# Convolution stage of a ConvNeXt-like block with a row recurrence: sums of squares added by GpSimd, per-token means and inverses of x kept in PSUM, loads of x, TensorE's x sums and VectorE's order moved

**Trace summary.** The page is one execution under the profiler, slowest core; times in us unless marked ns, Lnnn a source line. Parts: engine busy times, 40 slices in busy tenths (PEclk is TensorE's granted clock), DMA queues, the critical chain, the costliest instruction groups (busy, mean ns, idle before and its releaser), DMA issues.

```text
span 763.5 us, 13011 instructions
## 1 busy us (share of the span) xinstructions
PE 681.6 (89%) x2939; PEld 399.9 (52%) x2939; DVE 621.4 (81%) x1037; ACT 490.3 (64%) x851; POOL 274.2 (36%) x259
## 2 busy tenths in 40 slices
PE   7719989879996889999999989999899998699992
PEld 5618877768785734444444444444444443465661
DVE  6894489999999678888888688886888878798887
ACT  6414675546563487777777677775777774488872
POOL 1632333233533003232232222322223235019995
PEclk9959999979998899999999999999999999899997
DMA  9984766647775302344444334443444446648995
GB/s 374 387 252 114 187 167 179 164 114 186 197 197 152 111 27 85 108 144 139 135 145 140 126 125 133 144 139 125 125 131 145 139 136 196 241 173 327 417 399 205
DMA packets 76367, 136.08 MB, mean 178 GB/s; under 512 B 14737, under 2 KB 49105, under 8 KB 74785
## 3 DMA queue, kind: packets, MB, share of 16 engines
q1 hardware_dynamic: 69440, 125.59, 49.1%
q0 software_dynamic: 6880, 10.01, 6.1%
HBM read 92.08 MB, written 33.80 MB: 165 GB/s over the span
## 4 chain that ended last, share of the span: by engine, by line
PE 62%; DVE 25%; issue 5%; ACT 3%; DMA 3%; DVEq 0%; POOL 0%; ACTq 0%; SPq 0%; POOLq 0%
PE bank_h L1331 15%; PE bank_o L1363 14%; PE bank_h L1414 9%; PE bank_tw L1356 8%; DVE arena L822 8%; DVE bank_tw L822 4%; DVE field L881 4%; PE bank_o L1257 4%; PE bank_y L1321 4%; PE bank_tw L1313 3%; PE bank_h L1281 3%; DVE field L882 3%; PE bank_h L1283 1%; DMA arena<-field 1%; ACT field L778 1%
## 5 line engine op out<-in xcount | busy, mean ns | idle before, releaser
L600 POOL TENSOR_TENSOR arena<-t_var,half 128x8 f32<-128x8 f32 x64 | 105.6, 1651 | 297.0 <-DVE t_var L1042 297.0
L1281 PE MATMUL bank_h<-field,arena 128*128 (+1 forms) x512 | 142.7, 403 | 39.1 <-DMA arena<-field 23.1
L723 ACT ACTIVATE arena<-bank_h,b_all 128x1024 f32<-128x1024 f32 x128 | 136.6, 1133 | 0.0
L1281 PEld LDWEIGHTS bank_h<-field,arena 128*128 128x128 f32 x512 | 101.3, 201 | 61.7 <-issue 45.8
L1331 PE MATMUL bank_h<-y_t,w_c 64*128 64x512 f32 x512 | 128.0, 618 | 1.4 <-ACT arena L723 1.4
L378 POOL DMA_DIRECT2D arena<-field x128 | 78.5, 618 | 127.7 <-PE bank_h L1283 117.7
L1363 PE MATMUL bank_o<-arena,w_s 128*64 128x512 f32 x512 | 124.0, 605 | 0.3 <-DVE arena L1106 0.3
L660 ACT ACTIVATE field<-bank_h,dwb 128x256 f32 (+1 forms) x128 | 61.8, 483 | 79.3 <-PE bank_h L1283 78.9
L1178 DVE SCALAR_TENSOR_TENSOR bank_h<-field,bn,bank_h 128x256 f32<-128x256 f32 (+1 forms) x188 | 76.9, 459 | 13.1 <-PE bank_h L1414 12.2
L1106 DVE SCALAR_TENSOR_TENSOR arena<-bank_o,cols,arena 128x512 f32<-128x512 f32 x64 | 48.0, 750 | 41.3 <-PE bank_o L1363 40.8
L1283 PE MATMUL bank_h<-arena 96*128 96x256 f32 x256 | 81.0, 399 | 0.0
(11 more groups left out here) (138 smaller groups left out, 945.7 us busy)
## 6 DMA issues: line engine op xcount, KB each, us to landing
arena<-in_taps SPq DMA_DIRECT2D x128, 192.0 KB, 2.7
arena<-in_x_blocks SPq DMA_DIRECT2D x64, 256.0 KB, 2.6
t_dram<-arena SPq DMA_DIRECT2D x64, 256.0 KB, 2.8
arena<-t_dram SPq DMA_DIRECT2D x32, 512.0 KB, 6.3
out<-arena SPq DMA_DIRECT2D x32, 512.0 KB, 4.8
arena<-r_dram SPq DMA_DIRECT2D x120, 128.0 KB, 2.8
arena<-field POOLq DMA_DIRECT2D x128, 73.5 KB, 3.2
field<-in_xa SPq DMA_DIRECT2D x8, 1056.0 KB, 12.1
```

The source lines that it names most:

```text
L600: pool.tensor_tensor(r, t_var[:, (k - 5) % 4, :].rearrange("p (t g) -> p t g", g=2), half[:].rearrange("p (t g) -> p t g", g=2), ALU.pow). ...
L723: nc.scalar.activation(hidden[:, kk % 2, q, :], bank_h[q][:], ACT.Gelu_apprx_tanh, bias=b1_all[:, q:q + 1]).then_inc(gelu_done, 1)
L1281: pe.matmul(conv_out[j], tap_ring[:, j, shift * P:(shift + 1) * P], strips[:, m, c, :, :, shift:shift + R_OUT], start=(shift == 0), stop=F ...
```

**Old kernel.**

| | us |
|---|---|
| median of 3 runs (lowest, highest) | 765.09 (762.46, 766.0) |
| time of the profiled execution | 765.9 |
| its span | 763.5 |
| TensorE busy in the span | 681.6 |
| VectorE busy in the span | 621.4 |
| ScalarE busy in the span | 490.3 |
| GpSimd busy in the span | 274.2 |

**Computes.**

```python
def _ln_c(v, eps=1e-06):          # over the 64 channels of each position
    m = jnp.mean(v, axis=1, keepdims=True)
    s = jnp.var(v, axis=1, keepdims=True)
    return (v - m) / jnp.sqrt(s + eps)

def conv(x):                       # on _ln_c(x)
    y = depthwise 7x7 convolution of x, + dw_b
    y = layer norm of y over channels (eps 1e-5), * ln_g + ln_b
    h = gelu(y @ w1.T + b1)        # 64 -> 256, tanh approximation
    return (h @ w2.T + b2) * ls    # 256 -> 64

def ffn(t):                        # t: (B, 256*64 tokens, 64), on _ln_t(t)
    Wx = batch norm of t @ W.T over all tokens, * gamma + beta
    y_t = sigmoid(Wx_t + y_(t-1) @ V.T)    # scan along the tokens
    return y

x = x + conv(_ln_c(x))
t = to_tokens(x)
t = t + ffn(_ln_t(t))
```

**Modification.**

- The second half of the loads of pair 1 of x (`x_in[2]`, `x_in[3]`) is issued by ScalarE's queue after the first four channels are kept, not by SyncE ahead of the convolution.
- TensorE's 32 x-sum matmuls of pair 1 stand ahead of the first convolved channel, not behind the eighth.
- The sums of squares of the convolution are added by GpSimd in SBUF, four channels at a time, three turns behind the issue of the halo copies, not by VectorE in PSUM.
- The mean and the inverse of the deviation of x, which the norm reads as second operands, lie in PSUM, not in SBUF; VectorE copies the mean there and writes the reciprocal there.
- VectorE's order in the convolution stage is another: norms come earlier, the sums of convolved channels of pair 0 later.

```diff
@@ -149,7 +148,13 @@
         conv_acc = arena[:, conv_acc_at:conv_acc_at + QUAD * 2 * ROWS2].rearrange("p (c n) -> p c n", c=QUAD)
         square_acc_at = conv_acc_at + SQUARES * BOTH
         square_acc = arena[:, square_acc_at:square_acc_at + SQUARES * BOTH].rearrange("p (c q) -> p c q", c=SQUARES)
-        assert square_acc_at + SQUARES * BOTH <= 30 * BLOCK
+        sums = arena[:, square_acc_at:square_acc_at + 2 * 2 * ROWS2].rearrange("p (i n) -> p i n", i=2)
+        squares_at = square_acc_at + SQUARES * BOTH
+        square_total = arena[:, squares_at:squares_at + QUAD * 2 * ROWS2].rearrange("p (c n) -> p c n", c=QUAD)
+        variance_at = squares_at + QUAD * 2 * ROWS2
+        x_mean_at = x_chunk_at + SQUARES * BOTH
+        assert x_mean_at + BOTH <= square2_at and variance_at + BOTH <= 32 * BLOCK + 4 * R_COLS + 8
+        x_mean, x_variance = arena[:, x_mean_at:x_mean_at + BOTH], arena[:, variance_at:variance_at + BOTH]
...
 
-        bank_tw = pb("bank_tw", 1024)
-        bank_t, bank_w = bank_tw[:, 0:512], bank_tw[:, 512:1024]
-        square_total = bank_tw[:].rearrange("p (c n) -> p c n", c=QUAD)
+        bank_t, bank_w = pb("bank_t", 512)[:], pb("bank_w", 512)[:]
         bank_y = pb("bank_y", 512)
         bank_h = [pb("bank_h0", 1024), pb("bank_h1", 1024)]
         bank_o = pb("bank_o", 512)
-        x_sum = [bank[:, 0:BOTH] for bank in (bank_o, bank_y)]
+        x_sum = means = [bank[:, 0:BOTH] for bank in (bank_o, bank_y)]
+        inverses = [bank[:, 0:BOTH] for bank in (bank_t, bank_w)]
...
@@ -393,7 +391,7 @@
 
             for c in range(TAP_RING):
                 load_taps(c, c, c)
-            for k in range(C // LATE_LOAD):
+            for k in range(2):
                 load_x(sp, 1, k * LATE_LOAD, LATE_LOAD, x_in[k])
             with rolled(sp, TAP_RING, C, TAP_RING) as i:
                 for k in range(TAP_RING):
@@ -579,17 +577,26 @@
                     for shift in range(2):
                         halo_copy(pool, side, shift, m, i, k % HALO_RING).then_inc(halo_in[k % HALO_RING], 16)
 
-            for k in range(5):
-                load_halo(0, k * TAP_RING, k)
-            with rolled(pool, 5 * TAP_RING, 14 * TAP_RING, CONV_TURN) as i:
-                for k in range(5, 5 + HALO_RING):
-                    load_halo(0, i + (k - 5) * TAP_RING, k)
-            for k in range(14, 16):
-                load_halo(0, k * TAP_RING, k)
-            with rolled(pool, 0, 15 * TAP_RING, CONV_TURN) as i:
-                for k in range(16, 16 + HALO_RING):
-                    load_halo(1, i + (k - 16) * TAP_RING, k)
-            load_halo(1, 15 * TAP_RING, 31)
+            def add_squares(turn):
+
+                group, quad = divmod(turn, GROUP // QUAD)
+                pool.wait_ge(conv_kept, (turn + 1) * QUAD)
+                kept = square2[:, group % 2, quad * QUAD:(quad + 1) * QUAD, :]
+                if group % GROUPS:
+                    pool.wait_ge(squares_added, turn)
+                    pool.tensor_tensor(square_total, square_total, kept, ALU.add).then_inc(squares_added, 1)
+                elif quad:
+                    if group:
+                        pool.wait_ge(squares_taken, 1)
+                    pool.tensor_tensor(square_total, square2[:, group % 2, 0:QUAD, :], kept, ALU.add).then_inc(
+                        squares_added, 2)
+
+            for turn in range(NP * C // TAP_RING + HALO_RING):
+                if turn < NP * C // TAP_RING:
+                    m, i = divmod(turn * TAP_RING, C)
+                    load_halo(m, i, turn)
+                if turn >= HALO_RING:
+                    add_squares(turn - HALO_RING)
...
@@ -669,10 +676,13 @@
             def keep_conv(m, g, half):
 
                 if past(m * GROUPS + g, 2):
-                    act.wait_ge(conv_summed, g + (m * GROUPS - 1))
+                    act.wait_ge(squares_added, g * 2 + (m * GROUPS - 1) * 2)
                 if g_squares(m, g):
                     for i in (0, CONV_RING):
                         keep_ring(m, g, half, i)
+                        if (g, i) == (0, 0):
+                            for k in range(2, C // LATE_LOAD):
+                                load_x(act, 1, k * LATE_LOAD, LATE_LOAD, x_in[k])
                         square_x(EARLY_SQUARES + 2 * g + i // CONV_RING)
...
                 square_x(n)
@@ -690,7 +700,7 @@
                     act.wait_ge(square_summed, EARLY_SQUARES)
                 keep_conv(0, g, g % 2)
                 if g == GROUPS - 2:
-                    root(1, inverses[1])
+                    root(1, x_variance)
...
@@ -706,7 +716,7 @@
 
             root(2, r_slots[:, 0])
             keep_conv(1, GROUPS - 2, 0)
-            act.wait_ge(conv_summed, NP * GROUPS - 2)
+            act.wait_ge(squares_added, (NP * GROUPS - 2) * 2)
...
-            def inverse(n, ap):
+            def inverse(n, to, ap):
                 dve.wait_ge(std_ready, n + 1)
-                link(dve.reciprocal(ap, ap))
+                link(dve.reciprocal(to, ap))
+
+            def keep_mean(m):
+                link(dve.tensor_scalar(means[m], x_mean, 1.0, None, ALU.mult))
...
@@ -887,44 +899,15 @@
             def conv_at(m, g, c):
                 return inner[:, m, g * GROUP + c:g * GROUP + c + QUAD, :, 0:ROWS2].rearrange("p c b t -> p (c b) t")
 
-            def sum_conv(m, g, start=0, end=GROUP):
-
-                dve.wait_ge(conv_kept, m * C + g * GROUP + end)
-
-                def kept(i, c):
-                    if i:
-                        return by_batch(square2[:, g % 2, c:c + QUAD, :])
-                    return conv_at(m, g, c)
-
-                acc = [by_batch(conv_acc), by_batch(square_total)]
-                quads = list(range(start, end, QUAD))
-                kinds = (0, 1) if m else (1,)
-                if g == 0:
-                    for i in kinds:
-                        last = add(acc[i], kept(i, 0), kept(i, QUAD))
-                else:
-                    for c in quads:
-                        for i in kinds:
-                            last = add(acc[i], acc[i], kept(i, c))
-                            if (c, i) != (quads[-1], 1):
-                                last.then_inc(conv_added, 1)
-                                links_added[0] += 1
-                            if c != quads[-1] and i == 1:
-                                dve.wait_ge(conv_added, links_added[0])
-                if end == GROUP:
-                    last.then_inc(conv_summed, 1)
-                    dve.wait_ge(conv_summed, m * GROUPS + g + 1)
-                else:
-                    link(last)
-
-            def sum_first_conv(g):
-
-                acc = by_batch(y_acc)
-                if g == 0:
-                    link(add(acc, conv_at(0, g, 0), conv_at(0, g, QUAD)))
-                else:
-                    link(add(acc, acc, conv_at(0, g, 0)))
-                    link(add(acc, acc, conv_at(0, g, QUAD)))
+            def sum_conv(m, g, quads=(0, 1)):
+
+                acc = by_batch(conv_acc if m else y_acc)
+                for quad in quads:
+                    dve.wait_ge(conv_kept, m * C + g * GROUP + (quad + 1) * QUAD)
+                    if g:
+                        link(add(acc, acc, conv_at(m, g, quad * QUAD)))
+                    elif quad:
+                        link(add(acc, conv_at(m, g, 0), conv_at(m, g, QUAD)))
...
             dve.wait_ge(x_summed, 1)
-            link(add(sum1, sum1, x_sum[0]))
-            link(dve.tensor_scalar(sum1, sum1, 1.0 / C, None, ALU.mult))
-            variance(means[0], inverses[0], inverses[0], EPS_CHANNEL, scratch1)
-            inverse(0, inverses[0])
+            link(add(x_mean, x_mean, x_sum[0]))
+            link(dve.tensor_scalar(x_mean, x_mean, 1.0 / C, None, ALU.mult))
+            variance(x_mean, x_variance, x_variance, EPS_CHANNEL, scratch1)
+            keep_mean(0)
+            inverse(0, inverses[0], x_variance)
...
@@ -974,47 +958,45 @@
             for n in range(PIECES, EARLY_SQUARES):
                 sum_x2(n)
             scale_weights()
-            for g in range(6):
-                sum_conv(0, g)
-                if g + 3 < GROUPS:
-                    norm_x(0, g + 3)
-                for n in range(EARLY_SQUARES + 2 * g, EARLY_SQUARES + 2 * g + 2):
-                    sum_x2(n)
-                if g >= 2:
-                    sum_x(ON_TENSOR[1] + 12 * (g - 2), ON_TENSOR[1] + 12 * (g - 1))
-            variance(means[1], inverses[1], inverses[1], EPS_CHANNEL, scratch1)
-            inverse(1, inverses[1])
-            norm_x(1, 0)
+            for j in range(3, GROUPS):
+                norm_x(0, j)
+                n = EARLY_SQUARES + 2 * (j - 3)
+                sum_x2(n)
+                sum_x2(n + 1)
+                if j > 3:
+                    sum_x(ON_TENSOR[1] + 12 * (j - 4), ON_TENSOR[1] + 12 * (j - 3))
+            sum_conv(0, 0)
+            sum_x2(NP * PIECES - 2)
+            sum_x2(NP * PIECES - 1)
```

(96 more changed lines are left out.)

**Estimate beforehand.** VectorE (to about 225 us), TensorE (213 plus about 5) and GpSimd, hardly keeping up, with waits between them, put the last channel at about 233 us instead of 268; later stages unchanged: -35 us, 731 us, range 713 to 752.

**After the run.** The edit cost 1.0% of the run time.

The change made the kernel slower: 772.51 us (median of 4 runs, 769.89 to 775.1) against 764.5 us for the kernel before beside it; ratio 1.0105, 95% interval 1.006 to 1.0149. The forecast was 731 us. Each time is the median of all runs of its kernel; of the ten runs with all loads of x early again, the two longest count as slow, and without them their median is 767.9 instead of 768.7 us.

What follows compares the result with a forecast made beforehand.

Steps and rivals of the forecast that it cites:

- 37 us of relief: Convolution stage: VectorE sheds 36.83 of its 180.07 us busy time, the work on the tile holding the sums of squares.
- the size of the blocking: Convolution stage: GpSimd's adds slow VectorE's plain adds by about half of 31 x 2.4 us, some 30 us; norms should escape.
- VectorE's end: VectorE's work in the convolution stage ends at 195 us without waits, moved to about 225 us by blocking.
- VectorE "without waits" from 52 to 195 us: Convolution stage: VectorE keeps about 143 us of work and runs it from 52 to 195 us without waits.
- TensorE's 166 us: Convolution from the first matmul at about 47 us: 128 channels x 1.30 us at full clock, 166 us, to 213.
- the 213 plus 5 that TensorE was given: TensorE's convolution ends at 213 us, plus about 5 us for taps and halos slowed by the moved loads.
- the forecast of 233 us for the last channel: End of convolution: with waits between the three engines, the last channel comes at about 233 us instead of 268.
- The start: Convolution start: halo landing falls from 9.90 to about 3 us, x sums fit earlier idle time, first matmul at about 47 us.
- the price put on the moved loads: Convolution stage: the moved loads of x slow taps and halos, costing about 5 us.
- The norms do escape: Convolution stage: VectorE's norms read one operand from PSUM and should escape blocking by GpSimd's adds.
- The rival named in the prediction: Convolution stage: norms blocked too, GpSimd's 74 us all on VectorE, halo copies late; about 770 us; no separate chance given.

**Why the prediction was wrong.**

**The main cause.** GpSimd's adds of the squares read SBUF, and a VectorE add with two SBUF inputs that meets one of them is held up until it is done. VectorE's 28 adds of convolved channels (1024 columns) went from 1221 to 2438 ns. Replacing GpSimd's adds by memsets that take as long (2.53 us against 2.36) but read nothing brought the adds back to 1221 ns and the kernel from 772.5 to 739.1 us: the blocking costs 33.4 us, of which 32.8 us lie ahead of the last convolved channel (276.4 us against 243.6). With the squares given back to VectorE the kernel took 753.4 us, so the move to GpSimd, meant as 37 us of relief, costs 19.1 us net. The Trainium skill, page "SBUF — State Buffer", section "Who interferes with whom", states that a VectorE instruction with two SBUF inputs contends with a GpSimd instruction that reads SBUF and not with one that only writes it; the memset run and the norms (2354 ns with one operand in PSUM, 3333 and 3020 ns with both in SBUF) agree with it. (These are means: nine of the 27 took 4.3 to 5.4 us, the others 2.36.)

**The step that failed: the size of the blocking.** The prediction knew the effect from one add at the end of the kernel (4.76 instead of 1.21 us) and named plain adds as its victims and norms as spared; both were right. It then counted half of 31 GpSimd adds at 2.4 us as "some 30 us", with no reason given for the half; the product is 37 us, and the adds are 30. It put this on VectorE's end only (195 to 225 us), still ahead of the last channel (233 us), so that the blocking cost the path next to nothing. Measured over the stage, the groups of plain adds take in the changed kernel against the memset run: 68.3 - 34.2, 18.0 - 12.6, 23.0 - 18.8 us for the three large ones, together 43.7 us. The small ones (528 and 264 columns, and one of 1056 that reads only the field) bring it to about 50 us, 1.7 us for each GpSimd add. That is more than the 37 us taken off, and it lay on the path: VectorE's plain adds are 48% of the chain of waits from 43 to 277 us. More than half of it lies in two stretches in which the two engines meet again and again: VectorE has four or six adds one behind the other, and a GpSimd that has fallen behind alternates halo issues and adds without a gap, so that a VectorE add can take a whole turn of GpSimd, 4.77 us. Of the four adds three did (18.0 us in all, 5.0 in the memset run), of the six two did and none of the others took less than 2.6 us (22.1 us in all; six undisturbed ones need 7.4). The whole of VectorE's busy time does not show that.

**A second step: VectorE "without waits" from 52 to 195 us, and TensorE's 166 us.** VectorE's work for pair 1 starts when the mean square of pair 1 is known, and that waits for squares that ScalarE takes between convolved channels. The reciprocal that opens pair 1 came at 153.2 us before, at 153.9 us in the changed kernel, and at 140.6 us with blocking gone. Even then the last channel was convolved at 243.6 us, not at the 213 plus 5 that TensorE was given, and VectorE had waited 17.4 and 16.5 us for ScalarE. From its first matmul to that point TensorE took 197 us instead of 166: it waited 12.6 us for taps and 2.4 us for halos, and after its longer waits the granted clock was 0.50 instead of the full clock that 1.30 us a channel stands for. So the forecast of 233 us for the last channel sat below what the kernel reaches without any blocking, and even without the late loads (237.7 us). Of the 43 us between 233 and the measured 276.4 us, 32.8 went with the blocking and another 5.9 with the late loads; 4.7 stay with both undone.

**A third: the late loads.** The start came as forecast: halo landing 2.6 us instead of 9.9, first convolution at 46.1 us (47 was said), x sums out of the way. But the price put on the moved loads, 5 us, came out larger: TensorE stood still for 5.5 and 4.5 us waiting for taps, and convolved the channels behind these waits at a granted clock of 0.50. A tap load of 192 KB took 14.1 us in the median between 54 and 71 us (15.1 us for the ninth channel's), beside two x loads of 2112 KB, against 2.8 us over the whole kernel. With all loads early the changed kernel took 768.7 us, the one with VectorE's squares 749.2 instead of 753.4, the one with memsets 733.0 instead of 739.1. The earlier start was thus given back with 4 to 6 us on top. The Trainium skill, page "DMA: Bandwidth & Descriptors", section "Issuing engines are not separate DMA queues", states that DMAs of different issuing engines run on the same 16 DMA engines and interleave; the slow taps here, issued by SyncE beside loads issued by ScalarE, agree.

**What was right.** The norms do escape (2354 ns throughout), and the PSUM operands are needed for it: with them in SBUF the kernel took 789.7 us. Without GpSimd's adds and the late loads the rest of the change (x sums, PSUM operands, VectorE's order) gives 749.2 against 764.0 us. The rival named in the prediction, that all of GpSimd's time lands on VectorE and the kernel takes about 770 us, came near the measured time, but partly by luck, as its mechanism was only half right: the norms were not blocked, and of the 74 us that GpSimd's adds took, about 50 landed on VectorE's plain adds.

**What to carry to other kernels.**

Before work moves from VectorE to GpSimd, count which of VectorE's remaining instructions read two SBUF tiles, and price the ones that can meet a GpSimd read. Where such instructions stand in a row and GpSimd runs with a backlog, each can take a whole turn of GpSimd (here 4.77 us for an add of 1.22). One operand in PSUM freed the norms from this; if not all can be so placed, the offload can cost more than it takes away, as 50 us against 37 did here. Ask also whether the held-up instructions lie on the path, and not only when their engine ends. And a large load moved off the start belongs where no small load with little lead (a ring of four taps) runs beside it.

**What the runs showed of the hardware that was not expected.**

A VectorE add that starts while GpSimd does not add can still lose. The one recorded from 196.52 us had 1.29 us until the next GpSimd add's recorded start at 197.81, and an undisturbed add takes 1.22 us; yet it ended at 201.27, after that GpSimd add, whose own length (2.36 us) shows no wait. Three in a row did so. The page "SBUF — State Buffer" of the Trainium skill, section "Who interferes with whom", lets the instruction that issues first have the ports; by the recorded starts that would have been VectorE's. The trace differs, and the measurement decides. Whether GpSimd claims its port before its recorded start, during the halo issues ahead of it, was not tried; halo issues alone do not hold up VectorE, as in the memset run, which has them too, the same four adds took 5.00 us. The other way round occurs too, once VectorE's add is under way: GpSimd's add at 241.45 us took 3.39 us, with a VectorE add running until 242.65 us.

An instruction of VectorE with one SBUF input can be hit as well: a scaling of 256 columns at 212.85 us took 1.81 us beside a GpSimd add, and in the memset run, where GpSimd only writes, the same instruction took 0.62 us; before, it took 0.43 us.
